# Scatters, transposed maxima, prefix counts and experts' weights given new places in a one-core transformer layer

**Profile.** How to read it: one execution, slowest core, us unless ns; L and a number is a source line. 1 busy time by engine, 2 the same in 40 slices (tenths; PEclk the granted TensorE clock), 3 DMA queues, 4 the chain that set the end, 5 groups by cost and what they waited for, 6 DMA issues and landing times. The chain is left out here.

```text
span 4040.2 us, 163674 instructions
## 1 busy us (share of the span) xinstructions
PE 3454.0 (85%) x72584; PEld 2982.0 (74%) x72584; DVE 2335.8 (58%) x4627; ACT 1401.0 (35%) x1655; POOL 1260.1 (31%) x1486
## 2 busy tenths in 40 slices
PE   6955999999989999999899999988999999299910
PEld 4535888878888888787798878878888787188810
DVE  5854666666265577653666767345667660366633
ACT  1320233334522233353133334522333345155511
POOL 1004433132353322223533222254332311122266
PEclk8987999999999999999998999999999999599955
DMA  3763111010311110003111000131100000444444
GB/s 114 210 157 102 33 33 38 15 33 15 90 57 33 33 31 25 21 23 106 43 33 41 23 23 23 47 92 33 33 26 20 29 7 16 139 137 147 142 125 140
DMA packets 241115, 251.45 MB, mean 62 GB/s; under 512 B 102808, under 2 KB 183676, under 8 KB 240300
## 3 DMA queue, kind: packets, MB, share of 16 engines
q1 hardware_dynamic: 219308, 197.69, 16.7%
q0 software_dynamic: 21120, 43.42, 3.5%
HBM read 149.52 MB, written 90.23 MB: 59 GB/s over the span
## 5 line engine op out<-in xcount | busy, mean ns | idle before, releaser
L852 DVE TENSOR_TENSOR att_acc<-att_pm,att_acc 128x512 f32<-128x512 f32 x1920 | 1247.4, 686 | 546.3 <-PE att_pm L955 226.9
L927 ACT ACTIVATE att_pt<-att_ps 128x1024 f32<-128x1024 f32 x560 | 573.8, 1025 | 1536.7 <-PE att_ps L958 1524.8
L955 PE MATMUL att_ps<-att_qx,table_x 68*128 68x64 f16 x8960 | 738.3, 196 | 7.2 <-issue 7.2
L958 PE MATMUL att_ps<-att_qz,table_z 128*128 128x64 f16 x8960 | 735.4, 195 | 10.2 <-issue 10.2
L930 ACT ACTIVATE att_pt<-att_ps 128x1024 f32<-128x1024 f32 x528 | 524.4, 1023 | 529.2 <-PE att_ps L966 499.1
L1051 PE MATMUL att_po<-att_pt,att_vn 128*32 128x128 f32 x17408 | 621.8, 278 | 36.3 <-issue 34.9
L958 PEld LDWEIGHTS att_ps<-att_qz,table_z 128*128 128x128 f16 x8960 | 628.8, 100 | 9.1 <-issue 9.1
L955 PEld LDWEIGHTS att_ps<-att_qx,table_x 68*128 68x128 f16 x8960 | 626.0, 100 | 10.7 <-issue 10.7
L1051 PEld LDWEIGHTS att_po<-att_pt,att_vn 128*32 128x32 f32 x17408 | 452.7, 110 | 135.3 <-issue 120.3
L951 PE MATMUL att_pm<-att_qs,att_kn 113*128 113x64 f16 x8672 | 444.8, 195 | 72.6 <-DMA att_gw<-in_gwT 54.7
L951 PE MATMUL att_ps<-att_qs,att_kn 113*128 113x64 f16 x8960 | 458.4, 195 | 35.3 <-DMA att_qs<-s_m 26.2
(11 more groups left out here) (209 smaller groups left out, 4214.5 us busy)
## 6 DMA issues: line engine op xcount, KB each, us to landing
att_qe<-s_q SPq DMA_DIRECT2D x256, 128.0 KB
moe_xs<-s_h SPq DMA_DIRECT2D x71, 256.0 KB, 3.1
s_y<-moe_y SPq DMA_DIRECT2D x71, 256.0 KB, 2.3
s_v<-prj_vx SPq DMA_DIRECT2D x32, 512.0 KB, 3.7
att_vn<-s_v SPq DMA_DIRECT2D x64, 256.0 KB, 3.6
att_qs<-s_q SPq DMA_DIRECT2D x128, 66.0 KB
prj_x<-in_x POOLq DMA_DIRECT2D x16, 512.0 KB, 4.3
att_kn<-s_k SPq DMA_DIRECT2D x128, 64.0 KB, 2.1
```

The source lines that it names most:

```text
L852: dve.tensor_tensor(held, got, held, ALU.max).then_inc(bank_done, 1)
L927: act.activation(pt[:, k % 2, :, t * 64:t * 64 + 64].rearrange("p h (x c) -> p x h c", x=2), ps[t][:, :, :].rearrange("p x (h c) -> p x h ...
L955: last = pe.matmul(groups[:, :, g], keep["table_x"][:, y:y + P], qx[0:G * D + G, s, x * (XQ // G) + g], start=False, stop=(g == XQ // G - ...
L958: last = pe.matmul(groups[:, :, g], keep["table_z"][:, y:y + P], qz[:, s, x * (XQ // G) + g], start=False, stop=(g == XQ // G - 1), skip_g ...
```

**Starting point.**

| what | value |
|---|---|
| median of three runs | 4044.67 us (4042.48 to 4047.84) |
| profiled execution's own time | 4041.84 us |
| span of the profile | 4040.2 us |
| TensorE busy in the span | 3454.0 us (85%) |
| VectorE, ScalarE, GpSimd busy | 2335.8, 1401.0, 1260.1 us |
| TensorE busy from 1150 to 1900 us | 705.14 of 750 us, granted clock 0.97 |
| TensorE busy from 3400 to 3500 us (end of attention) | 40.61 of 100 us, granted clock 0.67 |
| TensorE busy from 3600 to 3700 us (experts) | 99.61 of 100 us, granted clock 1.00 |
| second four experts' loads, first issue | at 3502.94 us |

**Computes.**

```python
h = _layernorm(x) * (1 + ca) + sa
# attention: causal, logits = (q.k + q.rel[clip(j - i + 511, 0, 511)]) / 4
x = x + ga * attention(h)
h = _layernorm(x) * (1 + cb) + sb
# experts: softmax gate over 8, top 2; weights are probs[..., :2] by rank
for e in range(8):
    y = relu(relu(h @ w1[e] + b1[e]) @ w2[e] + b2[e]) @ w3[e] + b3[e]
    out = out + cw[..., e:e + 1] * y
return x + gb * out
```

**Patch.** A count step now makes two products for all four blocks, and VectorE adds up the running counts. The scatters move from the count step to the step in which a block's rows are transposed: two of them for each block. The turn steps of a block are dealt over the following block. The plan places its steps by estimated times instead of by their number. The waits for the gate's weights move to the first logits. In the experts' phase two experts' weights are loaded ahead of the first tile, the others beside the tiles (each expert has at least one tile, so tile t needs no expert above t), and the table of rows for the final fetch is computed behind the last tile.

```diff
-        return out + [("turn", n, 0, r, r + 1) for r in range(4)] + [("rows", n, 0, 0, 1)]
+        return out
+    def turn_steps(n):
+        return [("turn", n, 0, r, None) for r in range(4)] + [("rows", n, 0, 0, 1)]
...
-                    for share, step, kind in ((0.15, 0, "norm"), (0.4, 0.07, "back"), (0.6, 0.14, "out"))]
+                    for share, step, kind in ((0.15, 0.03, "norm"), (0.35, 0.1, "back"), (0.5, 0.17, "out"))]
...
+    place_time = lambda i, j, part: 1.0 if part == 2 else 1.5 if near(i, j) else 0.45
+    step_time = {"near": 0.46, "far": 0.22, "turn": 0.44, "rows": 0.12, "norm": 0.44, "back": 0.22, "out": 0.43,
+                 "turn_h": 0.22, "logit": 0.9, "count": 0.3}
...
+        late = turn_steps(n + AHEAD) if maxima and (n + 1) % NB == 0 else []
+        end = 0.9 if late else 1.0
+        line = [((at + 0.5) / len(maxima) * end, 0, at, s) for at, s in enumerate(maxima)]
+        line += [((at + 0.7) / 5.5, 1, at, s) for at, s in enumerate(turning)]
+        line += [(share, 2, at, s) for at, (share, s) in enumerate(tokens)]
+        line += [(2 + at, 1, at, s) for at, s in enumerate(late)]
...
+        for share, kind, at, s in sorted(line, key=lambda s: s[:3]):
+            while place + 1 < len(places) and (now < share * total or s[0] == "norm" and place < 2):
+                place += 1
+                now += places[place]
+            now += step_time[s[0]]
...
+        turning = [] if late or not maxima else turn_steps(n + AHEAD)
...
-                    if n >= RING and n % JT == 0:
-                        pool.wait_ge(h_out, (n - RING + JT) * 2 * 16)
+                    if n >= RING:
+                        pool.wait_ge(h_out[n % 2], ((n - RING) // 2 + 1) * 2 * 16)
...
-                    for n in range(c * JT, (c + 1) * JT):
-                        for k in range(2):
-                            pool.indirect_dma_start(io["s_h"][:, :], bass.IndirectOffsetOnAxis(ap=keep["row"][:, n, k:k + 1], axis=0),
-                                                    h[:, n % RING, :], None).then_inc(h_out, 16)
+                    for k in range(2):
+                        pool.indirect_dma_start(io["s_h"][:, :], bass.IndirectOffsetOnAxis(ap=keep["row"][:, n, k:k + 1], axis=0),
+                                                h[:, n % RING, :], None).then_inc(h_out[n % 2], 16)
...
-                    if kind == "count":
-                        scatter(n)
+                    if kind == "turn_h" and n >= RING - 2:
+                        late = max(n + 3 - NBLK, 0)
+                        for m in range(n + 2 - RING + max(late - 1, 0), n + 3 - RING + late):
+                            scatter(m)
...
-                            pe.wait_ge(bank_done, behind + 1)
+                            pe.wait_ge(bank_done, last_max[n] + 1)
...
-                        for t in range(JT):
-                            out = full[:, t * NX:(t + 1) * NX]
-                            for m in range(t):
-                                pe.matmul(out, ones[:, :], both[:, m, :], start=(m == 0), stop=False, skip_group_check=True)
-                            pe.matmul(out, before[:, :], both[:, t, :], start=(t == 0), stop=True, skip_group_check=True)
-                        for t in range(JT):
-                            last = pe.matmul(full[:, JT * NX:(JT + 1) * NX], ones[:, :], both[:, t, :], start=(t == 0), stop=(t == JT - 1),
-                                             skip_group_check=True)
+                        for half, what in ((0, before), (1, ones)):
+                            last = pe.matmul(full[:, half * JT * NX:(half + 1) * JT * NX], what[:, :], both[:, :, :].rearrange("p j n -> p (j n)"),
+                                             start=True, stop=True, skip_group_check=True)
...
-                pe.wait_ge(weights, NW)
                 order(score=score, weigh=weigh, bank=bank)
...
-                for e in range(NW):
-                    load_weights(e)
...
-                for e in range(NW, NX):
-                    load_weights(e)
...
+                load_weights(0)
+                load_weights(1)
...
                 for t in range(4):
                     load_tile(t)
+                load_weights(2)
+                load_weights(3)
                 for t in range(NT + 1):
                     if t + 4 < NT:
                         load_tile(t + 4)
+                    if t + NW < NX:
+                        load_weights(t + NW)
...
-                for e in range(NX):
+                for e in range(2):
                     split_weights(e)
...
+                    if t + 2 < NX:
+                        split_weights(t + 2)
...
-                pe.wait_ge(w_split, NX)
...
+                    if t < NX:
+                        pe.wait_ge(w_split, t + 1)
```

More of the change, by code:

```diff
@@ L496, in max_steps, with token_steps @@
             out += [("near" if near(i, j) else "far", n, j, x, None if at == 0 else x + 1 if other else 4) for x in range(4)]
-        return out + [("turn", n, 0, r, r + 1) for r in range(4)] + [("rows", n, 0, 0, 1)]
-    def token_steps(n):
+        return out
+    def turn_steps(n):
+        return [("turn", n, 0, r, None) for r in range(4)] + [("rows", n, 0, 0, 1)]
+    def token_steps(n, first):
         out = []
-        first = 2.4 / (3 * (n % NB + 1)) if n < NBLK else 0
         if 0 <= n - 1 < NBLK:
             out += [(max(share, first + step), (kind, n - 1))
-                    for share, step, kind in ((0.15, 0, "norm"), (0.4, 0.07, "back"), (0.6, 0.14, "out"))]
+                    for share, step, kind in ((0.15, 0.03, "norm"), (0.35, 0.1, "back"), (0.5, 0.17, "out"))]
         if 0 <= n - 2 < NBLK:
@@ L511, in token_steps @@
         if 0 <= n - 4 < NBLK and (n - 4) % JT == JT - 1:
-            out += [(0.5, ("count", (n - 4) // JT))]
+            out += [(0.6, ("count", (n - 4) // JT))]
         return out
     TAIL = 4
-    plan, number = {}, 0
+    place_time = lambda i, j, part: 1.0 if part == 2 else 1.5 if near(i, j) else 0.45
+    step_time = {"near": 0.46, "far": 0.22, "turn": 0.44, "rows": 0.12, "norm": 0.44, "back": 0.22, "out": 0.43,
+                 "turn_h": 0.22, "logit": 0.9, "count": 0.3}
+    plan, number, turning = {}, 0, []
@@ L519, in phase_attention @@
     for n in range(-AHEAD, NBLK + TAIL):
         maxima = max_steps(n + AHEAD) if n + AHEAD < NBLK else []
[L521 to L525, removed]
-            behind = None
[L527 to L530, removed]
-            number += 1
@@ L532, in phase_attention @@
-    number_of = {s: m for steps in plan.values() for m, _, s in steps}
+        places = [place_time(n % NB, j, part) for j in range(n % NB + 1) for part in range(3)] if 0 <= n < NBLK else [1.0]
+        rest = sum(step_time[s[0]] for s in maxima + turning)
+        total = sum(places) + rest
+        tokens = token_steps(n, sum(places[:3]) / sum(places) if 0 <= n < NBLK else 0)
+        late = turn_steps(n + AHEAD) if maxima and (n + 1) % NB == 0 else []
+        end = 0.9 if late else 1.0
+        line = [((at + 0.5) / len(maxima) * end, 0, at, s) for at, s in enumerate(maxima)]
@@ new lines, in phase_attention @@
+        line += [((at + 0.7) / 5.5, 1, at, s) for at, s in enumerate(turning)]
+        line += [(share, 2, at, s) for at, (share, s) in enumerate(tokens)]
+        line += [(2 + at, 1, at, s) for at, s in enumerate(late)]
+        plan[n], mine, turns = [], [], []
+        now, place = places[0], 0
+        for share, kind, at, s in sorted(line, key=lambda s: s[:3]):
[3 more added lines that the diff above has]
+            now += step_time[s[0]]
+            behind = None
+            if kind < 2:
+                numbers = turns if kind else mine
+                behind = numbers[-s[4]] if s[4] else None
+                numbers.append(number)
+            plan[n].append((number, behind, s[:4] if kind < 2 else s, place))
+            number += 1
@@ L534, in order @@
+        turning = [] if late or not maxima else turn_steps(n + AHEAD)
+    last_max = {}
+    for steps in plan.values():
+        for m, _, s, _ in steps:
+            if s[0] in ("near", "far"):
+                last_max[s[1]] = m
+    number_of = {s: m for steps in plan.values() for m, _, s, _ in steps}
     def order(score=None, weigh=None, bank=None, step=None):
@@ L539, in order @@
             step(n)
-            steps, done = plan[n], 0
-            places = 3 * (n % NB + 1) if 0 <= n < NBLK else 1
-            for place in range(places):
+            for place in range(3 * (n % NB + 1) if 0 <= n < NBLK else 1):
                 j, part = place // 3, place % 3
@@ L553, in order @@
                     weigh(n - 1, (n - 1) % NB, pairs_before(n) - 1)
[L554 to L557, removed]
+                for number, behind, s, at in plan[n]:
+                    if at == place:
+                        bank(number, behind, *s)
     with PhaseMemory(nc, "att") as a:
@@ L585, in phase_attention @@
```

(81 more changed lines are left out.)

**Outcome.** Faster: a run takes 3.3% less time than it did.

The kernel takes 3910.78 us (median of four runs, 3909.79 to 3918.93) against 4043.57 us of the kernel before beside it: a ratio of 0.9674, 95% interval 0.9662 to 0.9686, or 132.8 us less. That is faster, as forecast, but by two thirds of the 195 us forecast, and just above the upper end of the range, 3910.

What follows compares the result with a forecast made beforehand. TensorE was taken to set the pace in attention, busy 705.14 of 750 us. The terms -115 - 45 - 38 - 8 = -206 us, taken as -195 from 4044.67, gave 3850 us, range 3795 to 3910.

Steps and rivals of the forecast that it cites:

- the residual stalls of the scatter pairs: In attention, stalls left by the 60 pairs of scatters that replace the bursts: 20 us left for them.
- the gain of the turns a block later: Waits around the maxima's transposes, 54.4 and 35.0 us, mostly vanish, -75 us; late rows of maxima return +30 us.
- scatters two per block: In attention, fifteen bursts of eight scatters go, giving 135 us, with 20 us left for residual stalls: -115 us.
- prefix counts: Count steps lose most of 28 weight-and-product passes, some 3 us become 0.6: 16 x 2.4 = -38 us.
- turns a block later, dealing by time: In attention, -75 us of waits at the maxima's transposes and +30 us of late rows: -45 us in the sum.
- less 11 set aside: The sum of -206 us was taken as -195, as dealing by time may shift some waits to VectorE.
- experts' phase: First tile load moves ahead of the second four experts' loads, about -15 us; 7 return: -8 us.
- The burst's price: GpSimd's eight scatters in a row idle TensorE 6.5 of 13 us; with 2.5 us of slow clock, 9 us per burst.
- The chain: On GpSimd, for the row of maxima, first issue to end of the second: 2.94 us, some 5 us with the landing.
- The 7 us set aside: In the experts' stage, splitting beside the first tiles and the late table of rows give back 7 us.
- the gate's weights are awaited later: The gate weights' wait at the start hides a later one, so moving it gives nothing.
- The strongest way to slower: Row of maxima late in all 62 later blocks by its whole 5 us: +310 us instead of 30, giving 4119 us.

Runs made afterwards that it cites:

- run 23: Not a run label: 23 counts gaps in "that run", the kernel before with only the scatters spread, two per block; 3974.68 us, ratio 0.9834.

**Why the prediction was wrong.**

The forecast was 3850 us, 195 us below before; measured are 132.8 us. The direction was right. The main cause of what was measured: spreading the scatters, alone, brings 68 us (4042.58 to 3974.68), and the prefix counts in two products, alone, 52.6 us (to 3989.98); the new plan of the steps brings nothing, since with the whole plan of before in the new kernel it takes 3904.46 us, ratio 0.9663 against 0.9674. The steps that failed are the residual stalls of the scatter pairs, set at 20 us and measured at 69, and the gain of the turns a block later, set at 45 us and measured at none.

| term | forecast, us | measured, us | by |
|---|---|---|---|
| scatters two per block | -115 | -68 | that part alone |
| prefix counts | -38 | -53 | that part alone |
| turns a block later, dealing by time | -45, less 11 set aside | +4 to +6, within the intervals | the new kernel with the plan of before |
| experts' phase | -8 | -13 | the two traces |

**The burst's price was right, the residual was not.** The step was: fifteen bursts of eight scatters at 9 us each go, less 20 us for residual stalls of the pairs that replace them. In the kernel with nothing but the scatters spread, the blocks that had a burst gain what 9.2 us per burst gives, but a block with a pair is 1.23 us longer than before on average, while blocks without a pair are unchanged; 56 pairs lie within the blocks and make 69 us. That TensorE did not stop in the first 2.5 us of a burst was taken as room for two scatters. But the gaps lag: in the burst the first one begins 2.7 us after the first issue (1611.94 to 1614.66), and with the scatters spread the gaps of one pair lie 1.8 to 2.8 us after its first issue at 1721.16, part of them behind the pair. The Trainium skill ("Runtime: NRT & Kernel Launch", section "Instruction fetch mechanics") says that an engine's sequencer fetches the following instructions over a DMA queue of its own while it executes. A late fetch would be one explanation of stalls without a releaser, but the traces speak against it: of the 92 such gaps in that run 23 overlap a packet of the instruction queues, and such packets are under way 21% of the time anyway; before it is 6 of 114. What holds TensorE there stays open.

**The transposes' waits went, and others came that cost more.** The step was: most of the 89 us that TensorE waited around the transposing and reducing of the maxima vanish when these steps are dealt out a block later, and 30 us return as rows of maxima that come late at the starts of batches. In the new kernel the two waits are 11.3 us, but the scores wait 49.8 us for rows (without the first block's wait), and three waits of other steps for VectorE make another 44.2 us (6.7 before), for which 11 had been set aside. At the start of the second batch's third block the row was ready at 1121.26 us and left GpSimd at 1126.46, behind a normalisation and two scatters, and TensorE stood for 6.87 us. The chain was priced from its own first issue; the queue ahead of it on GpSimd was left out, and the spread scatters had been put into that queue by the same change.

**The clock makes the long waits dearer.** With the plan of before in the new kernel TensorE idles 158.9 us between the first and the last block's copy, and no wait is longer than 2.8 us. The new plan idles 153.4 us, but nine of its waits last 3.5 to 7.9 us. TensorE then stands at the lower of the two clock levels (1.2 instead of 2.4 GHz) for 143.4 us instead of 54.6, and its busy time is 2782.5 us instead of 2762.1. Two of these waits side by side: behind the 6.87 us the granted clock is 0.70 over 9.47 us, and the second block of the second batch is 30.05 us long instead of 21.25; in the third, around the end of a wait of 5.41 us for the maxima's reduction, the clock is 0.55 from 1146 to 1152 us, and 31.4 us became 36.2. The Trainium skill ("TensorE: Matmul & The Clock Gate", section "What's actually happening") says that the clock follows how busy the engine has been; these rows agree. The sum had counted a slow clock for the bursts and not for the late rows. This account is read from the traces; no run holds the clock fixed.

**The two halves of the plan cannot be priced one by one.** Dealt by number, the turns' delay takes the kernel from 0.9663 to 0.9766 of before; with dealing by time it takes it from 0.9755 to 0.9674. Dealt by number with late turns, the scores wait 96.9 us for rows, and TensorE stands at the lower clock for 191.1 us; dealt by time with turns in the same block, the waits at the transposes stay, maxima wait 50 us for VectorE, and it is 119.5 us. Together each removes part of the other's wait, and the sum is nought. Dealing by time came with other shares for the normalising and counting steps; these were not tried by themselves, and neither was why the rows are less late when steps are dealt by time.

**Counts and experts' phase were sized low.** A count step was priced at some 3 us before and 0.6 after. It fell to 0.5 or 0.6 us as forecast (1.0 the last), but had taken 3.2 to 3.9 us (6.1 the last), so the 16 steps became 46.3 us shorter on TensorE and not 38. In the experts' phase the first tile's load is issued 12.3 us earlier after the phase's start, and nearly all of it stays: from that load to the end it is 4040.2 - 3514.43 = 525.8 us before and 3908.2 - 3383.41 = 524.8 after. The 7 us set aside for splitting weights beside the first tiles did not come.

That the gate's weights are awaited later gave nothing to speak of, as forecast: the first block ends 2.9 us earlier. The strongest way to slower, rows late by a whole chain in every block, did not come as such: of the 49.8 us that scores waited for rows, 45.7 fall into the first six blocks of the batches.

**What to carry to other kernels.**

Price a burst that is spread out by what each piece still costs where it lands, and read the gaps for some microseconds behind the piece, not only beside it. When a step is moved later to remove a wait, follow its result through every in-order queue up to its consumer, with all that the same change puts into that queue; the slack of the shortest stage decides. Compare the longest waits and the granted clock, not only the sum of the waits: here few long waits cost more than many short ones of the same sum. Two changes of an order that each lose alone may be neutral together, so they are tested as a square of four, not one by one.

**What the runs showed of the hardware.**

A short chain of VectorE can be held up by GpSimd. In the third block of a batch the gate's chain on VectorE falls into GpSimd's spreading products; the kernel after, timelines of both:

```profile
1143.90 3.73 POOL L757 TENSOR_TENSOR att_qx<-att_qe,mask_i 64x1024 f16<-64x1024 f16 x2
...
1145.86 1.83 DVE L924 TENSOR_TENSOR att_o<-iota,att_topf 128x32 f32<-128x32 f32 x1
...
1298.37 0.19 DVE L924 TENSOR_TENSOR att_o<-iota,att_topf 128x32 f32<-128x32 f32 x1
```

The same comparison of 128x32 takes 1.83 us there and 0.19 elsewhere, and the chain from the logits to the choice 6.0 us instead of 2.0 in the third block of three batches (4.6 in the kernel before). The maxima's reduction stands behind that chain on VectorE, and TensorE's longest wait for it, 5.41 us, ends there. The Trainium skill ("SBUF — State Buffer", section "Who interferes with whom") says that a VectorE instruction with two inputs in SBUF contends with a GpSimd instruction that reads SBUF; this instruction has two such inputs, and the rows agree.
